# Layer 0's attention: TensorE turns a head's probabilities before it makes the scores of the head three further on

## The edit

For each head t of layer 0 TensorE now issues the turns of head t first and the scores of head t+3 after them. No instruction is added, removed or resized, and the orders of the other engines stay as they are.

```diff
                 for t in range(HEADS):
+                    turn_probs(L0, t)
                     if t + 3 < HEADS:
                         scores0(t + 3)
-                    turn_probs(L0, t)
                     for unit in FILL0[t]:
                         fill(L0, unit)
                     if t >= L0.side:
```

## What the kernel has to compute

```python
# layer 0, attention
q = proj(query, wq, bq); k = proj(key, wk, bk); v = proj(value, wv, bv)      # 16 heads
scores = jnp.einsum('bhqd,bhkd->bhqk', q, k) / np.sqrt(KEY_SIZE)
scores = jnp.where(mask[:, None, :, :], scores, -1000000000.0)
attn = jax.nn.softmax(scores, axis=-1)
x = jnp.einsum('bhqk,bhkd->bhqd', attn, v)
x = x.transpose(0, 2, 1, 3).reshape(B, -1, H)
return jnp.einsum('bsh,oh->bso', x, wo) + bo
```

## Where the time went without the edit

| | before |
|---|---|
| time, median of 3 runs (lowest to highest) | 191.91 us (190.95 to 193.19) |
| the profiled execution's own time | 191.47 us |
| its span, slowest core (all cores) | 189.7 us (187.0 to 189.7) |
| TensorE (PE) busy over the span | 175.9 us (93%) |
| VectorE (DVE) / ScalarE (ACT) busy over the span | 141.2 us (74%) / 120.6 us (64%) |
| 36 to 45 us (heads in the middle of layer 0), busy of 9.00 us: PE / DVE / ACT | 8.96 / 7.81 / 8.67 us |
| 45 to 53.5 us, busy of 8.50 us: PE / DVE / ACT | 8.35 / 7.28 / 7.67 us |
| granted TensorE clock in both stretches | 1.00 |

### Its profile

One profiled execution on the slowest core, in us unless ns is written; L12 is line 12 of the kernel. 1 busy time (PEld: TensorE's weight loads), 2 busy tenths in 40 slices (PEclk: granted clock), 3 DMA queues, 4 the chain that ended last, 5 costly groups with the idle time before them and its releaser, 6 DMA issues.

```text
span 189.7 us, 4225 instructions; the slowest of 8 cores (187.0 to 189.7 us)
## 1 busy us (share of the span) xinstructions
PE 175.9 (93%) x1654; PEld 144.2 (76%) x1654; DVE 141.2 (74%) x321; ACT 120.6 (64%) x212; POOL 59.1 (31%) x70
## 2 busy tenths in 40 slices
PE   7459989999999999999999999999999999988793
PEld 7227977777767789888787888878888897885682
DVE  3026799979987987885769887765687896595992
ACT  5343769998986056369465776647757687276430
POOL 8008580006813920000003634425324445200000
PEclk9966999999999999999999999999999999999999
DMA  5882789699139500000000000000003200000000
GB/s 128 173 252 72 180 196 208 220 300 331 72 107 313 247 3 0 0 0 3 2 0 5 0 0 3 0 0 5 0 0 112 112 2 3 0 3 0 0 3 28
DMA packets 4867, 14.63 MB, mean 77 GB/s; under 512 B 880, under 2 KB 1904, under 8 KB 3952
## 3 DMA queue, kind: packets, MB, share of 16 engines
q1 hardware_dynamic: 4416, 14.16, 25.6%
q10 hardware_dynamic: 432, 0.20, 0.4%
HBM read 11.09 MB, written 0.13 MB: 59 GB/s over the span
## 4 chain that ended last, share of the span: by engine, by line
PE 69%; DVE 17%; DMA 5%; issue 4%; ACT 3%; SPq 1%; DVEq 0%
PE ps_t L556 11%; PE ps_o L667 10%; PE ps_j L539 7%; PE ps_t L550 7%; PE ps_s L616 7%; DMA t_ctxT<-ctxT_dram 5%; PE ps_j L550 4%; PE ps_s L599 3%; PE ps_s L539 3%; DVE t_probs L1142 2%; PE ps_s L718 2%; PE ps_t L813 2%; PE ps_s L838 2%; PE ps_o L539 2%; DVE t_pt L1162 2%
## 5 line engine op out<-in xcount | busy, mean ns | idle before, releaser
L897 ACT ACTIVATE t_probs<-t_probs,t_negmax 128x1024 f32<-128x1024 f32 x32 | 36.9, 1154 | 8.4 <-DVE t_negmax L1142 8.3
L909 ACT ACTIVATE t_pt<-ps_t 128x512 f32<-128x512 f32 x43 | 24.0, 597 | 12.1 <-PE ps_t L556 11.9
L556 PE MATMUL ps_t<-t_ident,t_probs 128*128 128x128 f32 x216 | 29.9, 276 | 0.8 <-DVE t_pt L1162 0.8
L556 PEld LDWEIGHTS ps_t<-t_ident,t_probs 128*128 128x128 f32 x216 | 24.3, 141 | 6.7 <-issue 3.1
L667 PE MATMUL ps_o<-t_pt,t_v 128*64 128x128 f32 (+1 forms) x416 | 23.1, 279 | 0.2 <-issue 0.2
L458 POOL TENSOR_SCALAR t_rec_wide<-t_rec 128x128 f32<-128x128 f32 x12 | 4.1, 340 | 57.6 <-DVE t_rec L1153 27.8
L1142 DVE CUSTOM_DVE_ANT_0 t_probs<-ps_s,t_mask_bias 128x1024 f32<-128x1024 f32 x16 | 19.4, 1219 | 2.3 <-PE ps_s L599 2.2
L485 POOL TENSOR_TENSOR t_w_fp<-t_w_fp,t_wblk 128x512 bf16<-128x512 bf16 x12 | 12.7, 1057 | 25.1 <-DVE t_w_fp L1397 25.1
L667 PEld LDWEIGHTS ps_o<-t_pt,t_v 128*64 128x64 f32 (+1 forms) x416 | 16.5, 124 | 4.7 <-issue 4.4
L1142 DVE CUSTOM_DVE_ANT_0 t_probs<-ps_s,t_fside 128x1024 f32<-128x1024 f32 x16 | 19.4, 1215 | 0.4 <-PE ps_s L616 0.4
L734 PE MATMUL ps_t<-t_clock 128*128 128x128 bf16 x214 | 13.9, 231 | 2.8 <-POOL t_clock L398 1.0
(11 more groups left out here) (253 smaller groups left out, 435.4 us busy)
## 6 DMA issues: line engine op xcount, KB each, us to landing
t_w_raw<-w_ff_dram SPq DMA_DIRECT2D x3, 1024.0 KB, 9.3
t_k<-t_k_hi SPq DMA_DIRECT2D x16, 128.0 KB, 2.4
t_k<-t_k_lo SPq DMA_DIRECT2D x8, 128.0 KB, 2.4
t_wk<-wk_dram SPq DMA_DIRECT2D x1, 1024.0 KB, 7.7
t_wq<-wq_dram SPq DMA_DIRECT2D x1, 1024.0 KB, 10.5
t_wv<-wv_dram SPq DMA_DIRECT2D x1, 1024.0 KB, 13.6
t_wp<-wp_dram SPq DMA_DIRECT2D x1, 1024.0 KB, 6.3
t_ctxT<-ctxT_dram SPq DMA_DIRECT2D x2, 256.0 KB, 4.4
```

Of the source, the lines that this page charges most:

```text
L556: mm = pe.transpose(bank[:, i * P:(i + 1) * P], piece, eye)
L897: act.activation(probs[:, t % NB, :], probs[:, t % NB, :], ACT.Exp, scale=-1.0, bias=negmax[:, n, t:t + 1], accum_out=den[:, n, t:t + 1]). ...
L909: act.activation(pt[:, g % 2, t % L.side, chunks, :].rearrange("p c q -> p (c q)"), turn_bank(L, t, half)[0], ACT.Copy).then_inc(s["copyac ...
```

## Expected

The prediction took TensorE to set the pace in layer 0's heads. It added +8.4 us for eleven steps and about 0.6 for a later start, less as much in the tail, written as +8.3: 200.2 us, range 197.0 to 203.5.

## On the chip

Change in run time: +4.3%.

The changed kernel takes 200.23 us (median of 4 runs), beside 191.55 us for the kernel before on the same chip. The ratio is 1.0426, 95% interval 1.0381 to 1.0472: 8.2 us slower, the interval being 7.3 to 9.0 us. The profiled execution took 199.01 us; its spans are 194.4 to 197.2 us.

A forecast was written before the change was run, and what follows sets the result against it.

The forecast's parts named there:

- TensorE sets the pace before, and scores can be made early there: Layer 0's heads, kernel before: TensorE busy 8.96 of 9.00 us, 2.03 us a head; maximum follows 0.20 us after VectorE came free.
- A loop of 3.2 us where VectorE makes the copy: Layer 0, seven of eleven steps between head 4's and head 15's maxima: each takes 3.2 us in place of 2.0.
- the half of turns, put at 0.58 us: Term of the layer 0 loop: time for TensorE's second half of turns, 0.66 us less overlap.
- TensorE keeps about 2.1 us where ScalarE makes the copy: Layer 0, the other four of the eleven steps, behind ScalarE's copies: about 2.1 us each.
- the predicted 30.8: Layer 0, head 4's maximum to head 15's: 7 x 3.2 + 4 x 2.1 = 30.8 us against 22.4, +8.4.
- The first of these maxima, head 4's, starts 0.6 us later: Layer 0, ahead of the eleven steps: the first maximum starts later by about 0.6 us.
- The tail behind the last scores gives 0.6 us back, having a head's turns less in it: Behind layer 0's last scores: one head's turns fewer, giving back as much as the late start's about 0.6 us.
- Nothing behind the heads has slack: After layer 0's heads: the next layer's keys start when these heads are through; no separate size given.
- The order might be neutral, the copies being done in time, at 192 us: Layer 0 heads: copies usually done before the second half, VectorE catches up; 192 us; chance of within 1% 0.04.
- The granted clock may fall in the gaps, 205 us or more: Layer 0's new gaps: the granted clock falls, giving 205 us or more; no chance of its own stated.

## Review

### Why the kernel became slower, and where the prediction was right or wrong

The change made the kernel 8.2 us slower (ratio 1.0426, 1.0381 to 1.0472), because it closed a loop between TensorE and VectorE. VectorE takes a head's maximum and then copies the turned half of an earlier head; TensorE's second half of turns needs that copy's PSUM bank; the scores of a later head now stand behind these turns; and VectorE's next maximum needs the scores. One round takes 3.05 us (maximum 1.15 until the copy starts, 0.74 to the turns, 0.41 to the scores, 0.75 to the next maximum), where the kernel before took 2.03 us a head on the average, with TensorE busy for 8.96 of 9.00 us. From the maximum of head 4 to that of head 15 there are eleven steps from one maximum to the next; seven of them stand behind a copy of VectorE and go round this loop, and they grew; the other four took 7.9 us together in place of 7.5. All eleven took 29.2 us in place of 22.4. The proof is that the loop can be opened at either end: with the scores put between the two halves of the turns the kernel took 193.7 us, and with the change kept and VectorE's copy made ahead of its maximum 193.4 us, in place of 200.2. The same reordering of VectorE in the kernel before moved nothing in sum (192.3 against 192.1 us). With VectorE making the copy of the first half for every head, in place of two of three, all eleven steps went round the loop, at 3.04 to 3.07 us each, and the time rose to 205.8 us. What the loop does not account for is 1.1 us: that much the swap still costs where VectorE's copy stands ahead of its maximum, and its cause stays open.

The Trainium skill, PSUM — Partial Sum Buffer, section Engine vs sequencer instructions, says that the queues of ScalarE and VectorE are strictly first in, first out, and that matmuls start in program order. The traces agree: in the changed kernel TensorE stood idle for 0.77 us ahead of turns whose bank was not free, with the scores, which needed nothing of it, next in its order.

The prediction gave 200.2 us. The median of the four runs is 200.23 us; the ratio, 1.0426 times 191.55 us, gives 199.7. Its points fared as follows.

- *TensorE sets the pace before, and scores can be made early there.* Right: 2.03 us a head, and in the head that the prediction read VectorE's next maximum starts 0.20 us after VectorE came free.
- *A loop of 3.2 us where VectorE makes the copy* (its terms add up to 3.25). The mechanism is right, and the seven steps behind a copy of VectorE are the ones that grew, but the size was 3.05 us. The term that was off is the half of turns, put at 0.58 us: in the changed kernel the scores start 0.41 us after it does (core 7, 56.93 to 57.34 us), while the trace gives the turns 0.65 us, an end that is modelled. The 0.58 came from turns with a different follower, the weighing of values, whose weight load stood 0.17 us in "issue" (kernel before, core 4, at 36.63 us, behind turns at 36.05); that of the scores did not. Seven times 0.15 us is 1.1 us too much.

```profile
36.63 0.38 PEld L667 LDWEIGHTS ps_o<-t_pt,t_v 128*32 128x32 f32 x16 [0.17 <-issue]
```

- *TensorE keeps about 2.1 us where ScalarE makes the copy.* Nearly, in the other four steps: 1.34, 2.06, 2.28 and 2.17 us (core 7), 7.85 in place of 8.4 us. The eleven steps together took 29.2 us in place of the predicted 30.8, so the loss here was +6.9 us and not +8.4.
- *The first of these maxima, head 4's, starts 0.6 us later.* It was mis-sized: it came 1.3 us later, counted from head 0's. For head 1 both halves of the turns stand behind VectorE's first copy, not one: its first half goes to the bank that head 0's first half had. TensorE waited from the end of the values' products until 29.47 us and then turned eight pieces, and only then made the scores (core 7):

```profile
28.64 0.69 DVE L1162 COPY t_pt<-ps_t 128x512 f32<-128x512 f32 x1
...
29.47 1.06 PE L556 MATMUL ps_t<-t_ident,t_probs 128*128 128x128 f32 x8 [0.58 <-DVE t_pt L1162]
...
30.29 0.71 PE L599 MATMUL ps_s<-t_k,t_q 96*128 96x512 f32 x2
...
31.03 1.23 DVE L1142 CUSTOM_DVE_ANT_0 t_probs<-ps_s,t_mask_bias 128x1024 f32<-128x1024 f32 x1 [1.05 <-PE ps_s L599]
```

- *The tail behind the last scores gives 0.6 us back, having a head's turns less in it.* Wrong, in its reason too: from head 15's maximum to the end it is 136.24 us after and 136.48 us before on core 7, and over all cores the two overlap (136.16 to 136.33 after, 136.17 to 136.48 before). The tail hangs on VectorE, not on TensorE's amount of work: the second half of head 13's turns waits for a copy that VectorE makes behind head 15's maximum. It starts 1.88 us after that maximum in both kernels (before, core 4: 53.49 to 55.37 us; after, core 1: 61.03 to 62.91 us). The turns that moved had lain in the shadow of that maximum. Before, and then after:

```profile
55.37 0.66 PE L556 MATMUL ps_t<-t_ident,t_probs 128*128 128x128 f32 x4 [0.28 <-DVE t_pt L1162]
```

```profile
62.91 0.66 PE L556 MATMUL ps_t<-t_ident,t_probs 128*128 128x128 f32 x4 [0.47 <-DVE t_pt L1162]
```

  Two runs bear it out. With VectorE's copy ahead of its maximum the tail is 135.0 us in either order of TensorE, 1.2 to 1.3 us shorter. With the change kept, head 13's turns then start, both halves together, 0.27 us after head 15's maximum (core 7):

```profile
54.03 1.22 DVE L1142 CUSTOM_DVE_ANT_0 t_probs<-ps_s,t_mask_bias 128x1024 f32<-128x1024 f32 x1
...
54.30 1.09 PE L556 MATMUL ps_t<-t_ident,t_probs 128*128 128x128 f32 x8
```

- *Nothing behind the heads has slack.* Right in its effect: the delay of head 15's maximum, 8.2 us on core 7, came through to the end less 0.2. That it goes by way of the next layer's keys, as the prediction has it, was not followed in the trace.

So the mechanism was right, and the total was hit so closely by luck: the eleven steps were put 1.5 us too dear, the start 0.7 us too cheap, and of the 0.6 us that the tail was to give back only 0.1 us came (0.2 on core 7). The prediction's terms (+8.4, +0.6, -0.6) make 8.4 us, where it writes 8.3; beside them stand 8.1 us measured on cores with an undisturbed clock.

- *The order might be neutral, the copies being done in time, at 192 us.* It did not come: the copies were late in each of the seven steps (3.04 to 3.07 us, before 1.81 to 2.87).
- *The granted clock may fall in the gaps, 205 us or more.* Between these heads it fell on one core of eight in the profile, and cost that core 2.5 us, not 5.

### What to carry to other kernels

Before two groups of work are swapped in one engine's order, write down for each what it waits for and who waits for it, and follow the arrows through the other engines' orders: a swap that puts a late wait ahead of work on which the late engine itself depends closes a loop, and its length is read from four rows of the timeline. Here the scores, for which VectorE waits, belonged ahead of the turns, which wait for VectorE (191.6 against 200.2 us); and the order of the other engine was the second place at which the loop opened (193.4 us). When such a loop is sized, take the overlap of two groups from a pair that follow each other in that order, not from another pair (0.41 us here, not 0.58). And where a reordering moves the total by nothing, look at the stretches: that of VectorE's copy, in the kernel before, cost 1.4 us in the heads and gave 1.3 us back behind them.

### What the runs showed of the hardware

With the gaps came a fall of TensorE's clock on some cores, and on others with the same gaps none. The windows of two cores of the changed kernel: us, busy us of each engine with instructions, granted clock, share of DMA, GB/s. First core 1, then core 6.

```profile
27.00:32.00 5.00, 2.91 (x21) 2.45 (x21) 3.05 (x7) 3.93 (x8) 0.00 (x0) 1.00 0.87 204
32.00:37.00 5.00, 3.51 (x37) 2.63 (x35) 3.57 (x8) 4.01 (x8) 0.30 (x1) 1.00 1.03 390
...
38.00:44.00 6.00, 5.61 (x33) 3.95 (x32) 1.86 (x5) 4.02 (x7) 0.00 (x0) 0.50 0.95 283
```

```profile
27.00:32.00 5.00, 2.91 (x23) 2.37 (x22) 3.78 (x9) 3.92 (x8) 0.00 (x0) 1.00 0.88 194
32.00:37.00 5.00, 3.51 (x26) 2.90 (x25) 3.21 (x7) 4.16 (x9) 0.30 (x1) 1.00 1.01 380
...
38.00:44.00 6.00, 4.86 (x56) 3.25 (x55) 4.09 (x10) 4.16 (x8) 0.00 (x0) 1.00 0.96 284
```

TensorE was busy for 2.91 and then 3.51 of 5.00 us on both. On core 1 the granted clock then stood at 0.50, which is 1.2 GHz, from 38 to 44 us, and the eleven steps took 31.83 us in place of 29.3; core 6 kept 1.00, 2.4 GHz. With VectorE making the copies of the first halves for every head it fell on two cores (35.98 and 36.15 us in place of 33.6). In the kernel before no core fell between 20 and 72 us. The fall costs little, 2.4 to 2.5 us, because it lengthens only TensorE's share of the loop: on core 1, from the turns (38.54 us) over the scores (39.30) to the next maximum (40.54), it took 2.00 us in place of 1.16, and the whole round 3.89 in place of 3.05. Core 1 had its first maximum 1.8 us earlier than core 7, so its span, 197.2 us, is next to that of core 3, which had no fall there (197.1): in the profiled run the fall added next to nothing to the time. In another run it may have: in that of 201.18 us the slowest core, 199.4 us, had the lowest clock of the eight (0.974), and the next core took 197.8; that run has no trace.

The Trainium skill, TensorE: Matmul & The Clock Gate, section Part 1: The HAM clock gate, tells of a gate with these two levels that follows TensorE's activity in windows which run free of the kernel, so that the point of a transition varies from run to run. The traces agree with the two levels and with a fall that differs between cores of equal work; that the phase of a window decided between core 1 and core 6 is argued here and not shown.
